# A third attention rebuilt around groups of four key tiles, in a four-layer gated cross-attention kernel

## Chip, core and metric

The kernel is one launch on one core of a Trainium2 chip. The metric is the device time of that launch in microseconds (us). A core has five engines that run side by side, each taking its own instructions in the order in which they are written: TensorE (PE in the profile, its weight loads PEld), VectorE (DVE), ScalarE (ACT), GpSimd (POOL), and SyncE (SP), which here only issues DMAs. They wait for each other through semaphores.

## The reference

Four layers act on a stream x of 8 x 256 = 2048 tokens of 128 numbers; each adds a gated cross attention to a context of 2048 tokens of 96 numbers, and then a gated feed-forward part. The change concerns the attention of the third layer. It has 8 heads of 128, and it attends over all 2048 context tokens at once, whatever sequence they belong to:

```python
qh = _split_heads(jnp.einsum('bnq,qi->bni', x, Wq))
kh = _split_heads(jnp.einsum('bmc,ci->bmi', context, Wk))
vh = _split_heads(jnp.einsum('bmc,ci->bmi', context, Wv))
sim = jnp.einsum('hid,hjd->hij', qh, kh) * SCALE
mean = jnp.mean(sim, axis=-1, keepdims=True)
sim = (sim - mean) * ATTN_MATRIX_SCALE + mean
attn = jax.nn.softmax(sim, axis=-1)
out = jnp.einsum('hij,hjd->hid', attn, vh)
...
x = x + jnp.tanh(g_xattn[2]) * _L2_xattn_ref(_layernorm(x, axis=-1), ctx_768, ...)
```

Subtracting the mean changes nothing under the softmax, so the factor 1.5 is folded into the scale.

## The kernel before, in words

Each stage is a block of instruction lists, one for each engine, written out by hand; the order of a list is the order in which that engine works. The third attention is `attention_wide`.

**Folding.** The key weights are multiplied into the query weights (`A`, 128 x 96 for each head) and the output weights into the value weights (`C`, 96 x 128), in `prepare`. Queries, keys and values therefore all live in the 96 dimensions of the context. Numbers that need more than fp16 are held as an fp16 "high" and an fp16 "low" part, and a product is three fp16 matmuls: high by high, high by low, low by high.

**Blocks and units.** A block `b` is one head and 512 queries: 8 heads x 4 query blocks = 32 blocks. A unit `n` is two key tiles of 128 context tokens: 8 units to a block (`u` counts them), 256 in all.

**One unit.** TensorE writes two tiles of scores (128 keys x 512 queries) into two PSUM banks: for each, a matmul with the keys `K1` (L1244), one with `K2` (L1245), and one with the 33 rows of `K3` (L1249), which adds the last low parts and the negative maximum; the two L1249 use different rows of the array and run together. Four banks hold the scores of two units. ScalarE takes the exponential twice, as fp32 `p` (L1340) and as fp16 `p_hi` (L1342). VectorE subtracts one half, GpSimd the other, to give `p_lo` (L1439, L1391). TensorE then adds the weighted context to the sums U in two banks (`UB` and `UB + 1`): 8 matmuls of 194 columns with `p_hi` (L1266), 8 of 97 with `p_lo` (L1269); column 97 of the context is one, so that U carries the softmax's denominator.

**The maxima.** Each query's maximum comes from fp16 scores: 16 matmuls to a block (L1217) and 16 reductions on VectorE (L1427). They are done two blocks ahead, two to a unit, and they share one PSUM bank, `MAXB`: each such matmul waits until VectorE has reduced the one before.

**Jobs.** Once to a block come: the queries three blocks ahead (L1201 to L1203 on TensorE, copied out by ScalarE at L1326, the low part subtracted by VectorE at L1418, then four DMAs); the row of maxima (four matmuls L1227, a copy on ScalarE L1330, a DMA); the sums U of the block before (copied to SBUF by ScalarE and VectorE, their two halves added by GpSimd, turned by TensorE at L1280, copied by ScalarE at L1358, multiplied with `C` in fp32 at L1288); and the division by the denominator while the output is added to x (L1462). These jobs share one bank, `JOB`.

The second and the fourth layer's attention (`attention_pairs`) take the exponential once, copy its fp16 part from SBUF on ScalarE, and leave all low parts to GpSimd.

Of the kernel before, what the change touches and what calls it, by code (L numbers as in the profile page):

```python
# [28 lines left out]
P = 128  # L29
D = 128  # L30
# [58 lines left out]
def persistent(nc, ctx):  # L89
# [16 lines left out]
    M.C = sb("C", [DC, LAYERS[2].H, D], F32)  # L106
# [41 lines left out]
def prepare(nc, M, d):  # L148

    with ExitStack() as ctx:  # L150
# [41 lines left out]
        with nc.Block() as block:  # L192
# [13 lines left out]
            def _(act):  # L206
# [20 lines left out]
                for g, (h, kind) in enumerate(groups):  # L227
                    if kind == "A":
                        act.wait_ge(prod, g + 1)
                        nc.scalar.activation(  # L230
                            M.A_hi[:, h:h + 4, :], M.ps[:, g % 6, 0:4 * DC].rearrange("p (h w) -> p h w", h=4),
                            ACT.Copy, scale=QS * L2.scale).then_inc(a_hi, 1)
                for n in (1, 3):
# [85 lines left out]
            def _(dve):  # L319
# [20 lines left out]
                na = 0  # L340
                for g, (h, kind) in enumerate(groups):
                    dve.wait_ge(prod, g + 1)
                    if kind == "A":
                        na += 1
                        dve.wait_ge(a_hi, na)
# [3 lines left out]
                    else:  # L349
                        nc.vector.tensor_scalar(  # L350
                            M.C[:, h:h + 4, :], M.ps[0:DC, g % 6, :].rearrange("p (h w) -> p h w", h=4),
                            M.gate[0:DC, 2:3], None, ALU.mult).then_inc(evac, 1)
# [751 lines left out]
def attention_wide(nc, M, layer):  # L1104
    L = LAYERS[layer]
    NB = L.H * NQ
    UQ = NT // 2
    NU = NB * UQ
    JOB, MAXB, UB = 6, 7, 4
    VW = DA + 1  # L1110
    MAXS = NT
    ps, A_hi, A_lo, C = M.ps, M.A_hi, M.A_lo, M.C

    with ExitStack() as ctx:
# [13 lines left out]
        p_hi = sb("p_hi", [P, 3, 2 * QB], F16)  # L1128
        p_lo = sb("p_lo", [P, 3, 2 * QB], F16)
        mpart = sb("max_part", [P, 2, MAXS], F32)  # L1130
        nmax = sb("neg_max", [P, 2, TQ], F16)
        UE = sb("u_parts", [P, 2, TQ, 2 * VW], F32)
        us = sb("u_sum", [P, 2, TQ, DC], F32)
        UT = sb("u_turned", [DC, 2, QB], F32)
        rden = sb("rden", [P, 2, TQ, 1], F32)

        ones_set, keys_loaded = sem("ones_set"), sem("keys_loaded")
# [4 lines left out]
        r_ready, r_done = sem("max_row_ready"), sem("max_row_done")  # L1142
        st_ready, p_done, hi_done = sem("scores_ready"), sem("p_done"), sem("p_hi_done")
        lo_a, lo_b, av_done = sem("p_lo_first_done"), sem("p_lo_second_done"), sem("av_done")
        ue_a, ue_b, us_done = sem("u_first_done"), sem("u_second_done"), sem("u_sum_done")
        t_ready, t_done, o_ready = sem("u_turned_ready"), sem("u_turned_done"), sem("o_ready")
        rden_done, o_done = sem("rden_done"), sem("o_done")
# [4 lines left out]
        def is_unit(n):  # L1152
            return 0 <= n < NU

        bias_added = sem("bias_added")
        with nc.Block() as block:
            @block.sync
            def _(sp):
# [3 lines left out]
                sp.dma_start(K2[64:P, :], M.ct_lo[0:64, :]).then_inc(keys_loaded, 16)  # L1162
                for r in (0, 64):
# [11 lines left out]
                def double(b):  # L1175
# [3 lines left out]
                    sp.dma_start(S3[64:97, c, :], S3[0:33, c, :]).then_inc(doubled[c], 16)  # L1179
# [11 lines left out]
            def _(pe):  # L1191
                def query(b):
                    h, qb = divmod(b, NQ)
# [11 lines left out]
                def max_scores(b, k):  # L1205
# [4 lines left out]
                    bank = MAXB  # L1210
                    if b < 2:
                        bank = (UB + 1, MAXB)[k % 2]
                        if step >= 2:
                            pe.wait_ge(m_done, step - 1)
                    else:
                        pe.wait_ge(m_done, step)
                    nc.tensor.matmul(ps[:, bank, :], S1[0:DC, b % 4, t * P:(t + 1) * P],  # L1217
# [3 lines left out]
                def max_row(b):  # L1221
                    pe.wait_ge(n_done, b + 1)
                    pe.wait_ge(q_done, min(b + 2, NB) if b else 3)
                    if b >= 3:
                        pe.wait_ge(o_done, 2 * (b - 2))
                    for t in range(TQ):
# [1489 lines left out]
```

## Time and profile before

| | before |
|---|---|
| median of 3 runs (lowest to highest) | 2306.45 us (2303.5 to 2310.02) |
| the profiled execution's own time | 2305.2 us |
| its span, first to last instruction | 2303.2 us |
| third attention, first query matmul to last addition | 791.4 to 1645.2 us |
| engines' busy share of the whole span: PE, DVE, ACT, POOL | 80%, 67%, 56%, 36% |

The profile is one execution; its time lies 1.25 us below the median. A row's time counts from the span's start. Busy time of PE overstates its work, since a matmul's row runs on while the next has begun: the distance from the start of one matmul to the start of the next is what it costs when nothing waits.

### The profile page before, as it was taken

To read this page: it belongs to the slowest core of one execution; us is meant where nothing else is said; L and a number is where in the kernel's file an instruction comes from. 1 tells how busy PE (TensorE), PEld (TensorE's weight loads), DVE (VectorE), ACT (ScalarE), POOL (GpSimd) and SP (SyncE) were. 2 spreads that over 40 slices of the span, in tenths; PEclk is the share of its full clock that TensorE was granted. 3 is DMA by queue.
4 is the path that set the end of the run, shared out by engine and by line. 5 is a ranking of instruction groups with operands and counts; after the bars stand their busy time and mean duration, and the time that the engine had idled before them with its cause. 6 is when DMAs were issued, how large, how long until landed. Compare 5 with 4: busy or idle time off the path is not lost. (4 is left out here: it accounts for less than half of the span.)

```text
span 2303.2 us, 52729 instructions
## 1 busy us (share of the span) xinstructions
PE 1837.0 (80%) x20185; PEld 1249.8 (54%) x20185; DVE 1553.0 (67%) x2981; ACT 1289.3 (56%) x1775; POOL 824.6 (36%) x775
## 2 busy tenths in 40 slices
PE   1799448898839499999999999999737658998497
PEld 1344236777727245555555555555526547777454
DVE  3767366676654477788778777887525466767588
ACT  2367216777634156666666666667425447777221
POOL 1100005555432323444444444444352335555210
PEclk9789769999959689999999999999758879999699
DMA  5401100000040200000000000000121010000000
GB/s 163 75 7 11 23 0 2 2 3 2 2 149 22 57 6 12 11 9 10 11 12 9 9 10 13 10 9 7 56 79 42 21 38 3 3 2 3 8 17 26
DMA packets 95327, 54.81 MB, mean 24 GB/s; under 512 B 43517, under 2 KB 88808, under 8 KB 94998
## 3 DMA queue, kind: packets, MB, share of 16 engines
q1 hardware_dynamic: 86900, 42.51, 7.7%
q0 software_dynamic: 3584, 6.36, 0.9%
q10 hardware_dynamic: 4610, 2.71, 0.5%
q8 instruction: 162, 2.65, 0.5%
q14 instruction: 71, 0.58, 0.1%
HBM read 30.16 MB, written 13.75 MB: 19 GB/s over the span
## 5 line engine op out<-in xcount | busy, mean ns | idle before, releaser
L1391 POOL TENSOR_TENSOR aw_p_lo<-aw_p,aw_p_hi 128x512 f16<-128x512 f32 x256 | 303.0, 1184 | 495.6 <-ACT aw_p_hi L1342 495.5
L1340 ACT ACTIVATE aw_p<-ps 128x1024 f32<-128x1024 f32 x256 | 262.2, 1024 | 260.7 <-PE ps L1249 260.7
L1427 DVE TENSOR_REDUCE aw_max_part<-ps 128x1 f32<-128x512 f32 x512 | 349.8, 686 | 77.4 <-PE ps L1217 74.5
L847 POOL TENSOR_TENSOR ap_p_lo<-ap_p,ap_p_hi 128x512 f16<-128x512 f32 x256 | 291.2, 1159 | 256.8 <-ACT ap_p_hi L994 166.6
L1266 PE MATMUL ps<-ctx_hi_lo,aw_p_hi 128*128 128x194 f16 x2048 | 290.8, 247 | 1.1 <-DVE aw_p_lo L1439 0.7
L1439 DVE TENSOR_TENSOR aw_p_lo<-aw_p,aw_p_hi 128x512 f16<-128x512 f32 x256 | 267.3, 1044 | 22.4 <-ACT aw_p_hi L1342 22.4
L1269 PE MATMUL ps<-ctx_hi_lo,aw_p_lo 128*128 128x97 f16 x2048 | 279.5, 207 | 0.0
L1342 ACT ACTIVATE aw_p_hi<-ps 128x1024 f16<-128x1024 f32 x256 | 260.5, 1018 | 0.0
L1217 PE MATMUL ps<-ctxT_hi,aw_queries 96*128 96x512 f16 x512 | 204.1, 400 | 36.2 <-DVE aw_max_part L1427 35.7
L1269 PEld LDWEIGHTS ps<-ctx_hi_lo,aw_p_lo 128*128 128x128 f16 x2048 | 200.4, 98 | 26.2
L1266 PEld LDWEIGHTS ps<-ctx_hi_lo,aw_p_hi 128*128 128x128 f16 x2048 | 199.7, 98 | 4.7 <-issue 3.7
L1062 DVE TENSOR_TENSOR ap_qk_lo<-ps,ap_qk_hi 128x512 f16<-128x512 f32 x128 | 88.6, 692 | 162.7 <-ACT ap_qk_hi L1006 162.7
L1244 PE MATMUL ps<-aw_queries,aw_keys 128*128 128x512 f16 x512 | 194.9, 381 | 0.0
L1245 PE MATMUL ps<-aw_queries,aw_keys 128*128 128x512 f16 x512 | 194.4, 380 | 0.0
L987 ACT ACTIVATE ap_p<-ps 128x1024 f32<-128x1024 f32 x128 | 131.1, 1024 | 88.7 <-PE ps L868 88.7
L1054 DVE TENSOR_REDUCE ap_neg_max<-ps 128x4 f16<-128x1024 f32 x128 | 156.0, 1219 | 2.4 <-PE ps L881 2.4
L994 ACT ACTIVATE ap_p_hi<-ap_p 128x1024 f16<-128x1024 f32 x128 | 135.3, 1057 | 4.1
L463 POOL TENSOR_TENSOR ln_rstd<-ln_var_eps,neg_half 128x8 f32<-128x8 f32 x12 | 20.3, 1690 | 312.6 <-DVE ln_var_eps L445 277.7
L2252 POOL DMA_INDIRECT result_scratch<-sf_y,sf_token_at x64 | 63.8, 996 | 159.9 <-ACT sf_y L2442 145.3
L1217 PEld LDWEIGHTS ps<-ctxT_hi,aw_queries 96*128 96x128 f16 x512 | 49.7, 97 | 122.2 <-DVE aw_max_part L1427 60.6
L930 PE MATMUL ps<-ap_v_hi,ap_p_hi 128*128 128x65 f16 x1024 | 106.5, 195 | 0.0
L932 PE MATMUL ps<-ap_v_lo,ap_p_hi 128*128 128x64 f16 x1024 | 106.4, 193 | 0.0
(414 smaller groups left out, 4956.5 us busy)
## 6 DMA issues: line engine op xcount, KB each, us to landing
sf_weights_raw<-in_L_w SPq DMA_DIRECT2D x24, 256.0 KB, 3.7
slot_scratch<-at_empty_rows SPq DMA_DIRECT2D x16, 260.0 KB
sf_fetched<-slot_scratch SPq DMA_DIRECT2D x16, 260.0 KB, 2.9
sf_weights_raw<-in_L_w SPq DMA_DIRECT2D x8, 512.0 KB, 3.7
x_norm<-result_scratch SPq DMA_DIRECT2D x8, 256.0 KB, 4.1
aw_queries<-aw_queries SPq DMA_DIRECT2D x32, 64.0 KB, 1.9
aw_queries<-aw_q_lo SPq DMA_DIRECT2D x32, 64.0 KB, 2.0
raw<-in_L_q SPq DMA_DIRECT2D x3, 512.0 KB, 12.7
```

The source lines that it names most:

```text
L847: nc.gpsimd.tensor_tensor(p_lo[:, i % 2, h, :], p[:, i % 2, h, :], p_hi[:, i % 2, h, :], ALU.subtract).then_inc(lo_done, 1)
L1054: nc.vector.tensor_reduce(NM[:, i % 2, :].rearrange("p (h r) -> p h r", h=2)[:, :, 0:2], ps[:, MB:MB + 2, :].rearrange("p h (t k) -> p h t ...
L1217: nc.tensor.matmul(ps[:, bank, :], S1[0:DC, b % 4, t * P:(t + 1) * P], M.ct_hi[0:DC, kb * QB:(kb + 1) * QB], start=True, stop=True).then_i ...
L1244: nc.tensor.matmul(o, K1[:, ks], S1[:, c, :], start=True, stop=False)
L1245: nc.tensor.matmul(o, K2[:, ks], S2[:, c, :], start=False, stop=False)
L1266: nc.tensor.matmul(ps[:, bank, at:at + 2 * VW - 2], p_hi[:, n % 3, cols], M.cv[:, kt, 0:2 * VW - 2], start=kt == 0 and t % 2 == 0, stop=False,
L1269: ins = nc.tensor.matmul(ps[:, bank, at:at + DA], p_lo[:, n % 3, cols], M.cv[:, kt, 0:DA], start=False, stop=kt == NT - 1, skip_group_chec ...
L1340: nc.scalar.activation(p[:, n % 2, :].rearrange("p (b q) -> p b q", b=2), s, ACT.Exp, scale=1.0 / QS).then_inc(p_done, 1)
L1342: nc.scalar.activation(p_hi[:, n % 3, :].rearrange("p (b q) -> p b q", b=2), s, ACT.Exp, scale=1.0 / QS).then_inc(hi_done, 1)
L1391: nc.gpsimd.tensor_tensor(p_lo[:, n % 3, QB:], p[:, n % 2, QB:], p_hi[:, n % 3, QB:], ALU.subtract).then_inc(lo_b, 1)
L1427: nc.vector.tensor_reduce(mpart[:, b % 2, k:k + 1], ps[:, bank, :], AX.X, ALU.max).then_inc(m_done, 1)
L1439: nc.vector.tensor_tensor(p_lo[:, n % 3, 0:QB], p[:, n % 2, 0:QB], p_hi[:, n % 3, 0:QB], ALU.subtract).then_inc(lo_a, 1)
```

## The change

`attention_wide` is written anew on all engines; the names of steps are kept where they do the same.

- A unit is still two key tiles, but TensorE's work is in groups `g` of four key tiles (two units): 4 groups to a block. The scores of one group fill all four banks. The `K1` and `K2` matmuls of the next group are in two halves (`scores_full`), each behind the exponential that frees its two banks; then follow its four matmuls with 36 rows of `K3` (`scores_rest`). The two units of the group before are weighted behind that.
- ScalarE takes the exponential once and copies `p_hi` from `p` in SBUF. GpSimd subtracts both halves of `p_lo`. VectorE does none.
- Both parts of the weighted context go into the same 97 columns of one bank: 24 matmuls of 97, 96 and 97 columns to a unit in place of 16 of 194 and 97.
- VectorE divides U while copying it from PSUM (`scaled`); TensorE turns the quotient; ScalarE copies it as fp16 high part and VectorE subtracts the low part (`turned`, new on VectorE); three fp16 matmuls a tile with `C_hi` and `C_lo` replace the fp32 ones and sum over the heads in a bank of their own (`YB`), so the addition to x comes once for each 512 queries. The blocks run over heads first. GpSimd no longer adds halves.
- The four rows of maxima come from one matmul, and VectorE writes them (`max_rows`), each nonzero for its own 128 queries.
- Only the first block's maxima are computed ahead of the loop; those of the second and third are done in block 0, two at a time.

```diff
--- before.py
+++ after.py
...
+    H = LAYERS[layer].H
+    NB = H * NQ
+    UG = NT // 4
+    NG = NB * UG
+    UB, YB, JOB, MAXB = 4, 5, 6, 7
...
+        def maxima(b, u, at):
+            if b == 0:
+                k = 8 * (u % 2) + 2 * at
+                return [(1 + u // 2, k), (1 + u // 2, k + 1)]
+            return [(b + 2, 4 * u + at)] if is_block(b + 2) else []
+
+        def max_bank(b, k):
+            return (YB, MAXB)[k % 2] if b < 3 else MAXB
...
+                    if b >= 3:
                         pe.wait_ge(m_done, step)
...
+                    elif step >= 2:
+                        pe.wait_ge(m_done, step - 1)
...
+                def scores_full(g, half):
+                    b, u = divmod(g, UG)
...
+                    if g >= 1:
+                        pe.wait_ge(exp_done, 2 * g - 1 + half)
+                    for i in (2 * half, 2 * half + 1):
+                        o, ks = ps[:, i, :], slice((4 * u + i) * P, (4 * u + i + 1) * P)
                         nc.tensor.matmul(o, K1[:, ks], S1[:, c, :], start=True, stop=False)
                         nc.tensor.matmul(o, K2[:, ks], S2[:, c, :], start=False, stop=False)
+
+                def scores_rest(g):
+                    b, u = divmod(g, UG)
+                    for i in range(4):
+                        ks = slice((4 * u + i) * P, (4 * u + i + 1) * P)
+                        rows = slice(64 * (i % 2), 64 * (i % 2) + XR)
+                        ins = nc.tensor.matmul(ps[:, i, :], K3[rows, ks], S3[rows, b % 4, :], start=False, stop=True)
+                        if i % 2:
+                            ins.then_inc(st_ready, 1)
...
+                        kt = 4 * u + 2 * half + i
+                        pe.wait_ge(lo_done, 2 * n + i + 1)
                         for t in range(TQ):
...
+                            o, cols = ps[:, UB, t * VW:t * VW + DA], slice(i * QB + t * P, i * QB + (t + 1) * P)
+                            nc.tensor.matmul(o, p_hi[:, n % 4, cols], M.cv[:, kt, 0:DA], start=kt + t == 0,
+                                             stop=False, skip_group_check=True)
+                            nc.tensor.matmul(o[:, 0:DC], p_hi[:, n % 4, cols], M.cv[:, kt, VW:VW + DC], start=False,
+                                             stop=False, skip_group_check=True)
+                            ins = nc.tensor.matmul(o, p_lo[:, n % 4, cols], M.cv[:, kt, 0:DA], start=False,
+                                                   stop=kt == NT - 1, skip_group_check=True)
...
+                for k in range(MAXS):
+                    max_scores(0, k)
+                pe.wait_ge(set_up, 3)
+                max_rows(0)
+                scores_full(0, 0)
+                scores_full(0, 1)
+                scores_rest(0)
                 for b in range(NB):
...
+                    for u in range(UG):
+                        g = UG * b + u
+                        some_maxima(b, u, 0)
+                        if is_group(g + 1):
+                            scores_full(g + 1, 0)
+                        some_maxima(b, u, 1)
+                        if is_group(g + 1):
+                            scores_full(g + 1, 1)
+                            scores_rest(g + 1)
+                        some_maxima(b, u, 2)
+                        if u == (0 if b else 2) and is_block(b + 1):
+                            max_rows(b + 1)
+                        weighted(2 * g)
+                        some_maxima(b, u, 3)
+                        weighted(2 * g + 1)
+                        if u == 1 and is_block(b - 1):
                             turn(b - 1)
...
+                        if u == 2 and is_block(b + 3):
                             query(b + 3)
...
+                        if u == 3 and is_block(b - 1):
                             project(b - 1)
...
+                        act.wait_ge(lo_done, 2 * n - 2)
...
+                def highs(n):
+                    act.wait_ge(exp_done, n + 1)
+                    if n >= 4:
+                        act.wait_ge(av_done, n - 3)
+                    nc.scalar.activation(p_hi[:, n % 4, :], p[:, n % 2, :], ACT.Copy).then_inc(hi_done, 1)
...
+                    nc.scalar.activation(UT_hi[:, b % 2, :], ps[0:DC, JOB, :], ACT.Copy).then_inc(thi_done, 1)
...
+                        if is_group(g + 1):
+                            for n in (2 * g + 2, 2 * g + 3):
+                                exps(n)
+                                highs(n)
+                        if u == 1 and is_block(b - 1):
                             turned(b - 1)
...
+                        if u == 2 and is_block(b + 3):
                             query(b + 3)
...
+                for n in range(2 * NG):
+                    pool.wait_ge(exp_done, n + 1)
                     pool.wait_ge(hi_done, n + 1)
+                    if n >= 4:
+                        pool.wait_ge(av_done, n - 3)
+                    for i in range(2):
+                        cols = slice(i * QB, (i + 1) * QB)
+                        nc.gpsimd.tensor_tensor(p_lo[:, n % 4, cols], p[:, n % 2, cols], p_hi[:, n % 4, cols],
+                                                ALU.subtract).then_inc(lo_done, 1)
...
+                    nc.vector.reciprocal(rden[:, b % 2], v[:, :, DC:DA]).then_inc(rden_done, 1)
...
+                    nc.vector.tensor_tensor(us[:, b % 2], v[:, :, 0:DC], rden[:, b % 2].to_broadcast([P, TQ, DC]),
+                                            ALU.mult).then_inc(us_done, 1)
...
+                def turned(b):
...
+                    nc.vector.tensor_tensor(UT_lo[:, b % 2, :], ps[0:DC, JOB, :], UT_hi[:, b % 2, :], ALU.subtract
+                                            ).then_inc(t_done, 1)
...
+                    for u in range(UG):
                         if u == 0 and is_block(b - 1):
...
+                            scaled(b - 1)
+                        some_maxima(b, u, 0)
+                        some_maxima(b, u, 1)
+                        some_maxima(b, u, 2)
+                        if u == (0 if b else 2) and is_block(b + 1):
+                            max_rows(b + 1)
+                        some_maxima(b, u, 3)
+                        if u == 1 and is_block(b - 1):
+                            turned(b - 1)
+                        if u == 2 and is_block(b + 3):
                             query(b + 3)
...
+                        if u == 3 and is_block(b - 1) and (b - 1) % H == H - 1:
+                            add((b - 1) // H)
...
```

On ScalarE, in each block, the two job copies (`aw_u_turned`, the sums turned; `aw_queries`, the queries) stood before the change between pairs of one unit each:

```order
L1358 ACTIVATE aw_u_turned<-ps 96x512
L1340 ACTIVATE aw_p<-ps 128x1024
L1342 ACTIVATE aw_p_hi<-ps 128x1024
L1326 ACTIVATE aw_queries<-ps 96x512
L1340 ACTIVATE aw_p<-ps 128x1024
L1342 ACTIVATE aw_p_hi<-ps 128x1024
```

and they stand now behind the four instructions of a whole group:

```order
L1358 ACTIVATE aw_p<-ps 128x1024
L1365 ACTIVATE aw_p_hi<-aw_p 128x1024
L1358 ACTIVATE aw_p<-ps 128x1024
L1365 ACTIVATE aw_p_hi<-aw_p 128x1024
L1371 ACTIVATE aw_u_turned_hi<-ps 96x512
L1358 ACTIVATE aw_p<-ps 128x1024
L1365 ACTIVATE aw_p_hi<-aw_p 128x1024
L1358 ACTIVATE aw_p<-ps 128x1024
L1365 ACTIVATE aw_p_hi<-aw_p 128x1024
L1351 ACTIVATE aw_queries<-ps 96x512
```

The copy of the sums and that of the queries moved from behind one unit's two exponentials to behind two exponentials and two copies.

On VectorE, around the low part of the queries (`aw_q_lo`), a block had reductions of maxima (`aw_max_part`) and subtractions (`aw_p_lo`):

```order
L1439 TENSOR_TENSOR aw_p_lo<-aw_p,aw_p_hi 128x512
L1427 TENSOR_REDUCE aw_max_part<-ps 128x1
L1418 TENSOR_TENSOR aw_q_lo<-ps,aw_queries 96x512
L1427 TENSOR_REDUCE aw_max_part<-ps 128x1
L1439 TENSOR_TENSOR aw_p_lo<-aw_p,aw_p_hi 128x512
L1427 TENSOR_REDUCE aw_max_part<-ps 128x1 x2
L1439 TENSOR_TENSOR aw_p_lo<-aw_p,aw_p_hi 128x512
L1427 TENSOR_REDUCE aw_max_part<-ps 128x1
L1462 SCALAR_TENSOR_TENSOR x_res<-ps,aw_rden,x_res 128x128 x2
```

Now a block has, from its first group on:

```order
L1422 TENSOR_REDUCE aw_max_part<-ps 128x1 x3
L1436 TENSOR_TENSOR aw_queries<-ps,aw_own_tile 4x512
L1422 TENSOR_REDUCE aw_max_part<-ps 128x1 x5
L1453 TENSOR_TENSOR aw_u_turned_lo<-ps,aw_u_turned_hi 96x512
L1422 TENSOR_REDUCE aw_max_part<-ps 128x1 x4
L1415 TENSOR_TENSOR aw_q_lo<-ps,aw_queries 96x512
L1422 TENSOR_REDUCE aw_max_part<-ps 128x1 x4
```

The subtractions for `aw_p_lo` are gone, and a second instruction that waits for ScalarE, the low part of the turned sums (`aw_u_turned_lo`), stands between the last maximum of one group and the first of the next.

On TensorE, one unit's scores before, ahead of its weighted matmuls (which follow the last row):

```order
L1217 MATMUL ps<-ctxT_hi,aw_queries 128x512
L1244 MATMUL ps<-aw_queries,aw_keys 128x512
L1245 MATMUL ps<-aw_queries,aw_keys 128x512
L1244 MATMUL ps<-aw_queries,aw_keys 128x512
L1245 MATMUL ps<-aw_queries,aw_keys 128x512
L1249 MATMUL ps<-aw_queries,aw_keys 128x512 x2
L1217 MATMUL ps<-ctxT_hi,aw_queries 128x512
```

and one group's scores now, in a block with no job in between (the weighted matmuls follow the last row):

```order
L1229 MATMUL ps<-ctxT_hi,aw_queries 128x512
L1252 MATMUL ps<-aw_queries,aw_keys 128x512
L1253 MATMUL ps<-aw_queries,aw_keys 128x512
L1252 MATMUL ps<-aw_queries,aw_keys 128x512
L1253 MATMUL ps<-aw_queries,aw_keys 128x512
L1229 MATMUL ps<-ctxT_hi,aw_queries 128x512
L1252 MATMUL ps<-aw_queries,aw_keys 128x512
L1253 MATMUL ps<-aw_queries,aw_keys 128x512
L1252 MATMUL ps<-aw_queries,aw_keys 128x512
L1253 MATMUL ps<-aw_queries,aw_keys 128x512
L1260 MATMUL ps<-aw_queries,aw_keys 128x512 x4
L1229 MATMUL ps<-ctxT_hi,aw_queries 128x512
```

The row-limited matmuls (L1249, now L1260) come four at once in place of two at a time, and a matmul for a maximum (L1217, now L1229) stands between the two halves of the scores.

## Rows read from the trace of the kernel before

**Rows 1.** Windows, third attention: busy us by engine; clock, DMA share, GB/s.
```profile
1200.00:1400.00 200.00, 191.16 (x1632) 115.05 (x1630) 159.03 (x250) 135.26 (x154) 81.43 (x70) 1.00 0.04 10
```

**Rows 2.** Timeline, third attention, units u=2 and u=3 of a block, named instructions.
```profile
1222.67 0.60 PE L1280 MATMUL ps<-ident,aw_u_sum 128*96 128x128 f32 x4
...
1223.11 0.38 PE L1217 MATMUL ps<-ctxT_hi,aw_queries 96*128 96x512 f16 x1
...
1223.53 0.69 DVE L1427 TENSOR_REDUCE aw_max_part<-ps 128x1 f32<-128x512 f32 x1 [0.92 <-PE ps L1217]
...
1224.29 0.39 PE L1249 MATMUL ps<-aw_queries,aw_keys 33*128 33x512 f16 x2
...
1224.61 0.39 PE L1217 MATMUL ps<-ctxT_hi,aw_queries 96*128 96x512 f16 x1
...
1225.85 0.38 PE L1201 MATMUL ps<-x_normT_hi,A_hi 128*96 128x512 f16 x1
...
1226.50 0.38 PE L1217 MATMUL ps<-ctxT_hi,aw_queries 96*128 96x512 f16 x1
...
1226.70 0.59 ACT L1326 ACTIVATE aw_queries<-ps 96x512 f16<-96x512 f32 x1
...
1227.33 0.69 DVE L1418 TENSOR_TENSOR aw_q_lo<-ps,aw_queries 96x512 f16<-96x512 f32 x1 [1.47 <-ACT aw_queries L1326]
...
1227.68 0.39 PE L1249 MATMUL ps<-aw_queries,aw_keys 33*128 33x512 f16 x2
...
1227.94 0.68 DVE L1427 TENSOR_REDUCE aw_max_part<-ps 128x1 f32<-128x512 f32 x1
1228.11 1.02 ACT L1340 ACTIVATE aw_p<-ps 128x1024 f32<-128x1024 f32 x1 [0.82 <-PE ps L1249]
...
1228.67 0.39 PE L1217 MATMUL ps<-ctxT_hi,aw_queries 96*128 96x512 f16 x1 [0.60 <-DVE aw_max_part L1427]
```

**Rows 3.** Timeline, third attention, the first query copy inside the loop over blocks.
```profile
841.06 0.59 ACT L1326 ACTIVATE aw_queries<-ps 96x512 f16<-96x512 f32 x1
```

**Rows 4.** Source view of line 1326: ns min/median/max, first and last start.
```profile
L1326 ACT ACTIVATE aw_queries<-ps x32: 593/594/594, 793.0 to 1562.1; 96x512 f16<-96x512 f32 x32
```

**Rows 5.** Timeline, second layer's attention in pairs, first and last of 24 matmuls.
```profile
420.34 0.19 PE L930 MATMUL ps<-ap_v_hi,ap_p_hi 128*128 128x65 f16 x1
...
421.03 0.19 PE L934 MATMUL ps<-ap_v_hi,ap_p_lo 128*128 128x65 f16 x1
```

**Rows 6.** Timeline, second layer's attention in pairs, ScalarE and GpSimd.
```profile
419.80 1.06 ACT L994 ACTIVATE ap_p_hi<-ap_p 128x1024 f16<-128x1024 f32 x1
...
420.76 0.26 ACT L1000 ACTIVATE ap_max_rows<-ps 128x128 f16<-128x128 f32 x1
...
420.99 2.27 POOL L847 TENSOR_TENSOR ap_p_lo<-ap_p,ap_p_hi 128x512 f16<-128x512 f32 x2 [2.69 <-ACT ap_p_hi L994]
...
422.25 1.02 ACT L987 ACTIVATE ap_p<-ps 128x1024 f32<-128x1024 f32 x1 [0.26 <-PE ps L868]
...
423.30 1.06 ACT L994 ACTIVATE ap_p_hi<-ap_p 128x1024 f16<-128x1024 f32 x1
```

**Rows 7.** Timeline, start of the third attention.
```profile
813.20 11.05 DVE L1427 TENSOR_REDUCE aw_max_part<-ps 128x1 f32<-128x512 f32 x16 [1.22 <-PE ps L1217]
```

**Rows 8.** Timeline, end of the third attention.
```profile
1644.12 1.12 DVE L1462 SCALAR_TENSOR_TENSOR x_res<-ps,aw_rden,x_res 128x128 f32<-128x128 f32 x4 [4.63 <-PE ps L1288]
```

**Rows 9.** Timeline, third feed-forward layer, TensorE after two of its waits.
```profile
1788.19 0.23 PE L2356 MATMUL ps<-sf_weights,sf_hidden_hi 128*128 x1 [2.00 <-DVE sf_hidden_lo L2615]
...
1798.96 0.23 PE L2356 MATMUL ps<-sf_weights,sf_hidden_hi 128*128 x1 [2.00 <-DVE sf_hidden_lo L2615]
```

**Rows 10.** Windows of that layer, columns as in the first group.
```profile
1788.00:1792.00 4.00, 3.81 (x44) 3.04 (x44) 2.68 (x7) 1.22 (x3) 0.98 (x1) 1.00 0.10 33
1800.00:1804.00 4.00, 4.00 (x42) 3.84 (x41) 1.57 (x4) 2.44 (x5) 0.00 (x0) 0.59 0.08 23
```

**Rows 11.** Timeline, third attention without maxima (block 31), GpSimd.
```profile
1621.01 1.67 POOL L1391 TENSOR_TENSOR aw_p_lo<-aw_p,aw_p_hi 128x512 f16<-128x512 f32 x1 [0.64 <-ACT aw_p_hi L1342]
```

More of the change, by code:

```diff
@@ L1218, in max_scores, with max_rows @@
+                    nc.tensor.matmul(ps[:, max_bank(b, k), :], S1[0:DC, b % 4, t * P:(t + 1) * P],
                                      M.ct_hi[0:DC, kb * QB:(kb + 1) * QB], start=True, stop=True
                                      ).then_inc(m_ready, 1)
-                def max_row(b):
+                def max_rows(b):
                     pe.wait_ge(n_done, b + 1)
[L1223 to L1226, printed above, removed]
-                        ins = nc.tensor.matmul(ps[0:1, JOB, t * P:(t + 1) * P], nmax[:, b % 2, t:t + 1],
-                                               M.ident16[:], start=True, stop=True)
-                    ins.then_inc(r_ready, 1)
@@ L1231, in scores @@
-                def scores(n):
-                    b, u = divmod(n, UQ)
+                    pe.wait_ge(q_done, min(b + 2, NB) if b >= 2 else 3)
+                    nc.tensor.matmul(ps[0:XR, JOB, 0:P], nmax[:, b % 2, :], M.ident16[:], start=True, stop=True
+                                     ).then_inc(r_ready, 1)
+                def scores_full(g, half):
+                    b, u = divmod(g, UG)
                     c = b % 4
-                    if n == 0:
+                    if g == 0:
@@ L1467, in _, with some_maxima @@
+                def some_maxima(b, u, at):
+                    for bb, k in maxima(b, u, at):
+                        largest(bb, k)
                 for b in range(3):
                     query(b)
-                for b in range(2):
-                    for k in range(MAXS):
-                        largest(b, k)
-                    neg_max(b)
-                lows(0)
+                dve.wait_ge(set_up, 3)
+                for k in range(MAXS):
+                    largest(0, k)
+                max_rows(0)
@@ L1474, in _ @@
                 for b in range(NB):
[L1475 to L1476 removed]
+                    for u in range(UG):
                         if u == 0 and is_block(b - 1):
[L1478 to L1494 removed]
@@ L1495, in _ @@
-                u_second(NB - 1)
-                denominators(NB - 1)
-                for half in range(2):
-                    add(NB - 1, half)
+                            scaled(b - 1)
[7 more added lines that the diff above has]
+                            turned(b - 1)
```

305 lines of the change are left out of this document (100 added, 205 removed).

## The prediction

> **What bounds the kernel now.** I read the windows of the third attention first. In a steady stretch of 200 us TensorE is busy 191 us, at a granted clock of 1.00, the 2.4 GHz level; VectorE 159, ScalarE 135, GpSimd 81 [rows 1]. TensorE is the bound there. The copies of the queries come once to a block: 841.06 is the first in the loop, 1562.1 the last of 29 [rows 3, 4], so a block costs (1562.1 − 841.06) / 28 = 25.75 us, and 32 of them make nearly the whole 850 us of this attention. All else is small beside what the change does to one block.
>
> The timeline of a unit then shows the prices. A matmul of 512 columns costs 0.22 (three of the query's lie between 1225.85 and 1226.50, 0.65); a pair of the row-limited ones 0.32 to the next matmul (1224.29 to 1224.61); the weighted sums of a unit 1.24 − 0.22 = 1.02 (1224.61 to 1225.85, less the maximum's matmul); the turn 0.44 (1222.67 to 1223.11) [rows 2]. The timeline shows one thing more: the single bank of the maxima ties TensorE to VectorE, and VectorE's list ties it to ScalarE. At the query job ScalarE copies at 1226.70, VectorE takes the low part 0.63 later, the next reduction 0.61 behind that, and TensorE's next maximum 0.73 behind that, having waited 0.60 [rows 2]. Chain from ScalarE's copy to TensorE: 0.63 + 0.61 + 0.73 = 1.97.
>
> **The change, part by part.** Call R the start of the first row-limited matmul of a group; a slot is R to the next R, four to a block.
>
> *TensorE's own work in a slot.* Two pairs of row-limited matmuls: 0.22 + 0.32 = 0.54 (first pair, then second). The weighted sums of a unit have 2320 columns in 24 matmuls against 2328 in 16; in the second layer 24 matmuls of about 65 columns start within 0.69 + 0.03 = 0.72 us [rows 5], so the number of matmuls is no limit and the price lies between 1.02 and 1.08; I take 1.04. Up to the end of the slot's weighting: 0.54 + 0.22 + 1.04 + 0.22 + 1.04 = 3.06. Then maximum, half the scores, and from the next maximum to R 1.18 (1223.11 to 1224.29 [rows 2], the same instructions): 0.22 + 0.87 + 1.18 = 2.27. Between those two maxima VectorE's reduction must fit: 0.42 + 0.73 = 1.15 [rows 2] against 1.09, a wait of 0.06. Slot: 5.39. One slot also has the new projection, 12 matmuls of 128 columns, 12 × 0.055 (a quarter of 0.22) = 0.66: 6.05; the division of the sums on VectorE falls in the next slot, beside that work, 0.06 more: 5.45. With the turn 5.83, with the query 6.04. Sum if TensorE sets all four: 23.37, that is 2.38 below today.
>
> *The two job slots.* ScalarE's list now serves four instructions, two exponentials and two copies, before it comes to the copy of the turned sums or of the queries. The first exponential starts 0.43 after R (1227.68 to 1228.11 [rows 2]). An exponential and its copy from SBUF cost 1.05 and 0.96 in the second layer (422.25 to 423.30; 419.80 to 420.76) [rows 6]: four take 4.02. Behind the job's copy VectorE stands for it in its list, with the next group's first reduction queued behind; the second maximum of that group waits for this reduction in the one bank, and all of the next scores wait behind that matmul. So R to R is 0.43 + 4.02 + 1.97 + 1.18 = 7.60 in each of these two slots. TensorE arrives at the waiting matmul at R + 3.06 + 1.09 + 0.44 = 4.59 (turn) or 4.80 (query), and goes on at 6.42: waits of about 1.8 and 1.6 us. Before, the same wait was 0.60, since ScalarE came to the copy behind one unit only, and VectorE's turned low part did not exist.
>
> *The block.* 7.60 + 7.60 + 6.05 + 5.45 = 26.70 against 25.75: +0.95, × 28 blocks = +26.6.
>
> *What goes away elsewhere.* VectorE's subtractions and GpSimd's addition of halves: neither engine was the bound [rows 1], so nothing by itself. GpSimd's two subtractions cost 2.27 a unit in the second layer and begin 0.13 after the copy [rows 6]; four groups of 4.54 make 18.2 of 26.7, and the second unit's first half is there before TensorE asks for it, so I cost it at nothing; the cover is the rest of the slot.
>
> *Start and end.* The second block's 16 reductions (11.05 us [rows 7]) no longer stand ahead of the loop: −8, since the new matmul and copy of the rows take part of it. Block 0 then makes 16 more maxima beside its own work: +4. Net −4 (0 to −8). The last two blocks have no maxima and no such chain; ScalarE and GpSimd alternate there: +1 (0 to +3). At the end the fp32 projection and four additions, a wait of 4.63 and 1.12 [rows 8], become fp16 matmuls and one addition for each 512 queries: −2 (0 to −3). The extra fp16 parts of `C` are made in `prepare`, beside the load of the weights: nothing, or +1 if that cover is gone.
>
> *Sum.* +26.6 − 4 + 1 − 2 = +21.6; on the profiled 2305.2 that is 2326.8, and 1.25 more for the median of the runs: **2328**. Bounds of the likeliest case: four instructions on ScalarE at 3.76 (each 0.10 less than its row's duration of 1.02 or 1.06, as 1.06 against 0.96 shows for one [rows 6]) take 0.26 from both job slots, −14.6, and with the low ends of start and end 2308; at their full durations, 4.16, +7.8, the weighting at 1.08 in the two other slots, +4.5, and the high ends +8: 2348.
>
> **The rivals.** *TensorE's list sets the block (faster).* If ScalarE's four instructions and the chain behind them end before TensorE arrives, the block is 23.37: 28 × −2.38 = −66.6, and −5: about 2235. It needs a job slot under about 6.0 where I have 7.60; equal to before is a job slot of 7.12. For it speaks that these prices of ScalarE come from another stage; against it that the order in the lists is fixed and the exponential alone has 1.02 in this attention too [rows 2]. Chance 0.12.
>
> *The clock falls in the new waits (slower still).* The feed-forward layer has waits of TensorE of 2.00 us: after one the clock was 1.00 in a window of 4 us, after the other 0.59 [rows 9, 10]. There the clock falls in some and not in others, and my two waits a block are shorter by 0.2 to 0.4. A 0.59 means that about 3.3 of 4 us ran at the 1.2 GHz level, the work of 1.65 us lost; part of it falls into the next wait. With one fall to a block +1.2 to +1.65, × 28 = +34 to +46: about 2368. [...] Chance 0.14.
>
> *GpSimd becomes the bound.* In a block without maxima one low part took 1.67 [rows 11]. At that price eight units need 8 × 3.34 = 26.7, all of the forecast block, and the slots without a job, at 5.4, wait for it: about +1 a block, +28, 2356. Against it stand the two halves in 2.27 [rows 6]. The Trainium skill ("GPSIMD Engine Reference") says that GpSimd shares its SBUF interface with VectorE where VectorE reads two SBUF inputs. VectorE's subtraction of `p_hi` from `p` was of that kind and is gone; no run here yet shows GpSimd without it in this attention. Chance 0.06.
>
> *The cost and the gain cancel.* A job slot of 7.1 to 7.3, by a quicker ScalarE or a shorter chain, gives a block of 25.7 to 26.1 and about 2305 to 2313. Chance 0.08.
>
> **How the numbers follow.** The likeliest case, 2308 to 2348 about 2328, has 0.60. A measurement of this kernel tells 0.3% from no change, 7 us, so "same" is 2299.5 to 2313.4. Faster is the first rival, 0.12. Same is the cancelling, 0.08, and the low edge of the likeliest, 0.03. Slower is the rest, 0.77. The range for 8 in 10 leaves out the faster rival and the clock's upper part: 2300 to 2375.
>
> **What the changed profile would show.** Right: ScalarE's copy of the turned sums and of the queries directly behind the `p_hi` copy of a group's second unit; VectorE's `aw_u_turned_lo` and `aw_q_lo` waiting on ScalarE, and the first reduction of the next group behind each; TensorE waiting on `aw_max_part` for about 1.6 to 1.8 us twice a block, some 60 times; copies of the queries 26.7 us apart; the clock at 1.00; exponential and copy about 2.0 a unit. Wrong on the fast side: these waits short and the copies 23.4 to 25 apart. Wrong on the slow side: a clock below 0.95 in the steady windows, or `aw_p_lo` as what TensorE's weighting waits for.

## The result, and the profile after

The changed kernel takes 2341.24 us (median of 4 runs, 2338.82 to 2344.85) against 2306.94 for the kernel before (4 runs, one more than in the table above): a ratio of 1.015, 95% interval 1.0131 to 1.017. It is slower by 34 us. The profiled execution has a span of 2339.1 us, 35.9 above the span before.

The windows of the third attention, columns as in [rows 1]:

```profile
1200.00:1400.00 200.00, 177.35 (x2017) 106.67 (x2017) 102.51 (x165) 124.29 (x130) 131.28 (x118) 0.99 0.04 11
```

TensorE is busy 177 of 200 us where it was 191 [rows 1]: it stands idle for 23 us, 14 more than before. No other engine comes near: VectorE fell to 103, GpSimd rose to 131. So TensorE waits for something. The timeline of one block says for what (named instructions; the value in brackets is the idle time ahead and what ended it):

```profile
1194.81 1.02 ACT L1358 ACTIVATE aw_p<-ps 128x1024 f32<-128x1024 f32 x1 [3.00 <-PE ps L1260]
...
1198.83 0.57 ACT L1351 ACTIVATE aw_queries<-ps 96x512 f16<-96x512 f32 x1
...
1199.43 0.69 DVE L1415 TENSOR_TENSOR aw_q_lo<-ps,aw_queries 96x512 f16<-96x512 f32 x1 [2.13 <-ACT aw_queries L1351]
...
1200.04 0.68 DVE L1422 TENSOR_REDUCE aw_max_part<-ps 128x1 f32<-128x512 f32 x1
...
1200.78 0.39 PE L1229 MATMUL ps<-ctxT_hi,aw_queries 96*128 96x512 f16 x1 [1.42 <-DVE aw_max_part L1422]
...
1201.96 0.60 PE L1260 MATMUL ps<-aw_queries,aw_keys 36*128 36x512 f16 x4
...
1202.39 1.02 ACT L1358 ACTIVATE aw_p<-ps 128x1024 f32<-128x1024 f32 x1 [2.99 <-PE ps L1260]
...
1208.57 1.03 ACT L1358 ACTIVATE aw_p<-ps 128x1024 f32<-128x1024 f32 x1 [2.07 <-PE ps L1260]
...
1208.68 0.39 PE L1229 MATMUL ps<-ctxT_hi,aw_queries 96*128 96x512 f16 x1
...
1209.00 0.23 PE L1236 MATMUL ps<-ident,aw_neg_max 128*36 128x128 f16 x1
...
1209.16 0.22 PE L1274 MATMUL ps<-ctx_hi_lo,aw_p_hi 128*128 128x97 f16 x1
...
1214.28 1.03 ACT L1358 ACTIVATE aw_p<-ps 128x1024 f32<-128x1024 f32 x1 [1.59 <-PE ps L1260]
...
1221.87 1.02 ACT L1358 ACTIVATE aw_p<-ps 128x1024 f32<-128x1024 f32 x1 [3.00 <-PE ps L1260]
```

Read it from the left end of the chain. ScalarE starts a group at 1194.81 and comes to the copy of the queries at 1198.83, after four instructions and without any idle time. VectorE has stood 2.13 us in its list for that copy; the reduction at 1200.04 had its input long before and only then gets its turn. TensorE, with 1.42 us of idle time, gets its maximum at 1200.78, and the group's row-limited matmuls come at 1201.96, 1.18 later. The group's first exponentials, 1194.81, 1202.39, 1208.57, 1214.28 and 1221.87, give the four slots of a block: 7.58, 6.18, 5.71 and 7.59, in sum 27.06.

TensorE's waits between 900 and 1600 us have one cause (us in total, times, longest):

```profile
PE ps L1229 <- DVE aw_max_part L1422: 79.3, 54, 1.6
```

The source view of the copy of the queries (ns min/median/max, first and last start), its first copy in the loop, and the last addition, from the timeline, give the length of the whole:

```profile
L1351 ACT ACTIVATE aw_queries<-ps x32: 573/575/593, 794.4 to 1609.1; 96x512 f16<-96x512 f32 x32
```

```profile
842.89 0.59 ACT L1351 ACTIVATE aw_queries<-ps 96x512 f16<-96x512 f32 x1
...
1685.54 0.75 DVE L1460 SCALAR_TENSOR_TENSOR x_res<-ps,gate_c,x_res 128x512 f32<-128x512 f32 x1 [0.94 <-PE ps L1305]
```

From the first copy in the loop to the last: 1609.1 − 842.9 = 766.2, against 721.0 [rows 3, 4]: +45.2. From the first copy of all to the first in the loop: 48.5 against 48.1, +0.4. From the last to the end of the attention at 1686.3: 77.2 against 83.1 [rows 4, 8], −5.9. What lies ahead of the first copy got 1.4 longer, what lies behind the attention 5.2 shorter; these lie in stages that the change does not touch, and no run here tells why. Sum: +45.2 + 0.4 − 5.9 + 1.4 − 5.2 = +35.9.

### The profile page after: what moved, and what is told of

Its sections match the earlier page's. It is cut to its first block and busy times, and to the rows that moved or that the text cites. A ratio compares the mean times of both kernels' runs of the same rounds, so it can differ in the third digit from the quotient of the medians.

```text
span 2339.1 us, 56102 instructions
## 1 busy us (share of the span) xinstructions
PE 1813.7 (78%) x22265; PEld 1234.6 (53%) x22265; DVE 1339.4 (57%) x2666; ACT 1278.4 (55%) x1713; POOL 1055.5 (45%) x1000
## 5 line engine op out<-in xcount | busy, mean ns | idle before, releaser
L1406 POOL TENSOR_TENSOR aw_p_lo<-aw_p,aw_p_hi 128x512 f16<-128x512 f32 x512 | 575.8, 1155 | 305.1 <-issue 280.6
L1274 PE MATMUL ps<-ctx_hi_lo,aw_p_hi 128*128 128x97 f16 x2048 | 294.0, 208 | 3.2 <-POOL aw_p_lo L1406 3.1
L1276 PE MATMUL ps<-ctx_hi_lo,aw_p_hi 128*128 128x96 f16 x2048 | 293.2, 209 | 0.0
L1278 PE MATMUL ps<-ctx_hi_lo,aw_p_lo 128*128 128x97 f16 x2048 | 292.5, 206 | 0.0
L1365 ACT ACTIVATE aw_p_hi<-aw_p 128x1024 f16<-128x1024 f32 x256 | 270.5, 1057 | 8.1
L1229 PE MATMUL ps<-ctxT_hi,aw_queries 96*128 96x512 f16 x512 | 200.6, 396 | 92.2 <-DVE aw_max_part L1422 91.9
L1276 PEld LDWEIGHTS ps<-ctx_hi_lo,aw_p_hi 128*128 128x128 f16 x2048 | 200.4, 98 | 26.4 <-issue 2.2
L1274 PEld LDWEIGHTS ps<-ctx_hi_lo,aw_p_hi 128*128 128x128 f16 x2048 | 198.7, 97 | 9.4 <-POOL aw_p_lo L1406 5.5
L1229 PEld LDWEIGHTS ps<-ctxT_hi,aw_queries 96*128 96x128 f16 x512 | 49.2, 97 | 212.4 <-DVE aw_max_part L1422 157.1
```

The lines of the kernel that those rows point to most:

```text
L1229: nc.tensor.matmul(ps[:, max_bank(b, k), :], S1[0:DC, b % 4, t * P:(t + 1) * P], M.ct_hi[0:DC, kb * QB:(kb + 1) * QB], start=True, stop=Tr ...
L1274: nc.tensor.matmul(o, p_hi[:, n % 4, cols], M.cv[:, kt, 0:DA], start=kt + t == 0, stop=False, skip_group_check=True)
L1276: nc.tensor.matmul(o[:, 0:DC], p_hi[:, n % 4, cols], M.cv[:, kt, VW:VW + DC], start=False, stop=False, skip_group_check=True)
L1278: ins = nc.tensor.matmul(o, p_lo[:, n % 4, cols], M.cv[:, kt, 0:DA], start=False, stop=kt == NT - 1, skip_group_check=True)
L1365: nc.scalar.activation(p_hi[:, n % 4, :], p[:, n % 2, :], ACT.Copy).then_inc(hi_done, 1)
L1406: nc.gpsimd.tensor_tensor(p_lo[:, n % 4, cols], p[:, n % 2, cols], p_hi[:, n % 4, cols], ALU.subtract).then_inc(lo_done, 1)
```

## The experiments

My theory after the result was that of the prediction: TensorE stands at the second maximum of a group, because VectorE's first reduction is queued behind a low part that waits for ScalarE's list. The rivals were that ScalarE's copies and GpSimd's low parts set the length of a slot, that a wait taken from one place comes back at another (the jobs' bank, the scores' banks), and that the total work of ScalarE counts, not its place. All outputs are computed in full in every kernel below. Each ratio is to runs of the kernel before taken beside the experiment; their median lay between 2304.79 and 2306.36, so times of different experiments compare to within some 2 us.

### VectorE's two low parts behind the second reduction

In VectorE's list, `turned` and `query` move behind the next group's first two reductions, that is by half a group:

```diff
                         some_maxima(b, u, 1)
+                        if u == 2 and is_block(b - 1):
+                            turned(b - 1)
+                        if u == 3 and is_block(b + 3):
+                            query(b + 3)
                         some_maxima(b, u, 2)
...
                         some_maxima(b, u, 3)
-                        if u == 1 and is_block(b - 1):
-                            turned(b - 1)
-                        if u == 2 and is_block(b + 3):
-                            query(b + 3)
```

> VectorE takes the low parts of the turned sums and of the queries behind the second reduction of the next group, not ahead of its first; nothing else changes. My theory (TensorE stands at its second maximum of a group, because the reduction of the first is queued behind a low part that waits for ScalarE): both job slots shrink from 7.59 to about 5.9 and 6.1, the block from 27.06 to about 23.9, 28 x -3.2 = -88, and the four falls of the clock that follow such a wait go too, -4: about 2248 us, no wait of TensorE over 0.5 us in a steady block. Rival, the jobs' bank: the low part comes later, so the query's matmuls wait for the bank and the gain is about half: 2295. Rival, the copies on ScalarE and the low parts on GpSimd set the slot: the waits turn up at the weighting, within 10 us of 2341.

Measured: 2245.67 us, ratio to the kernel before 0.974 (0.9724 to 0.9756), where 2248 was forecast. No multiplication, copy or reduction is added or taken away, and the kernel is 95.6 us faster than the changed one. The windows:

```profile
1200.00:1400.00 200.00, 198.96 (x2321) 120.86 (x2318) 116.62 (x186) 143.79 (x152) 149.16 (x133) 1.00 0.05 12
```

TensorE is busy 199 of 200, and the timeline of the query's job shows why:

```profile
1227.01 0.57 ACT L1351 ACTIVATE aw_queries<-ps 96x512 f16<-96x512 f32 x1
...
1227.89 0.69 DVE L1422 TENSOR_REDUCE aw_max_part<-ps 128x1 f32<-128x512 f32 x1 [0.48 <-PE ps L1229]
1228.50 0.68 DVE L1415 TENSOR_TENSOR aw_q_lo<-ps,aw_queries 96x512 f16<-96x512 f32 x1
...
1228.65 0.61 PE L1260 MATMUL ps<-aw_queries,aw_keys 36*128 36x512 f16 x4
```

ScalarE's copy stands where it stood, behind four instructions. But the reduction at 1227.89 now waits only for its matmul, and the low part comes behind it, with its input ready. The copies are 23.86 apart (1203.15, then 1227.01).

### Each of the two alone

The first kernel moves only `turned`, the second only `query`, by the same lines.

> Only the low part of the turned sums moves behind the second reduction of the next group; that of the queries stays. My theory: that slot goes from 7.59 to 5.9, the query's stays at 7.58; block 25.4, 28 x -1.7 = -47, and the falls of the clock, which all followed the turn's wait of 1.63, go: about 2290. Rival, the wait is one for both jobs and moves to the one that is left: block unchanged, within 10 us of 2341.

> Only the low part of the queries moves behind the second reduction of the next group. My theory: the query's slot goes from 7.58 to 6.1, the turn's stays at 7.59; block 25.6, 28 x -1.48 = -41: about 2300, with the clock's falls behind the turn's wait still there. Rival, the wait moves to the other job: within 10 us of 2341.

Measured: 2287.77 (ratio 0.9924, 0.9899 to 0.9949) and 2295.75 (0.996, 0.9946 to 0.9975). The waits of TensorE from 900 to 1500 us, of the first and of the second:

```profile
PE ps L1229 <- DVE aw_max_part L1422: 35.8, 26, 1.4
```

```profile
PE ps L1229 <- DVE aw_max_part L1422: 40.7, 26, 1.6
```

In each the wait of the other job is left, at its old length, and nowhere else does one appear. The two gains, 53.5 and 45.5, add up to 99.0, both moves together gave 95.6; the runs of the first kernel alone spread by 11 us. So the waits are two, and within that spread they are independent. The second kernel is 4 us faster than forecast: I expected the falls of the clock behind the wait of the turned sums to stay, and none of its 29 waits of about 1.63 us was followed by one.

### ScalarE's two copies between the units

```diff
-                            for n in (2 * g + 2, 2 * g + 3):
-                                exps(n)
-                                highs(n)
+                            exps(2 * g + 2)
+                            highs(2 * g + 2)
                         if u == 1 and is_block(b - 1):
                             turned(b - 1)
                         if u == 2 and is_block(b + 3):
                             query(b + 3)
+                        if is_group(g + 1):
+                            exps(2 * g + 3)
+                            highs(2 * g + 3)
```

> VectorE's order stays as in the changed kernel; ScalarE takes the two job copies between the two units of a group and not behind both. My theory: the copy then waits for TensorE's turn or query (R + 3.6, R + 3.8 with R the first row-limited matmul) and not for four instructions (R + 4.45), so the job slots are 3.6 + 1.97 + 1.18 = 6.75 and 6.95 in place of 7.59: block 25.6, 28 x -1.48 = -41: about 2299, TensorE's waits at the maximum about 0.8 us. Rival, ScalarE's stall pushes the second unit's exponential into the next scores: the wait moves to the scores' bank, block 26.5 to 27, 2325 to 2341. Rival, ScalarE's place does not matter, VectorE's does: 2341.

Measured: 2306.88 (ratio 1.001, 1.0 to 1.0019). ScalarE's timeline over the slot of the turned sums:

```profile
1197.22 1.02 ACT L1358 ACTIVATE aw_p<-ps 128x1024 f32<-128x1024 f32 x1 [1.59 <-PE ps L1260]
...
1200.51 0.59 ACT L1371 ACTIVATE aw_u_turned_hi<-ps 96x512 f16<-96x512 f32 x1 [1.18 <-PE ps L1289]
...
1204.10 1.02 ACT L1358 ACTIVATE aw_p<-ps 128x1024 f32<-128x1024 f32 x1 [0.99 <-PE ps L1260]
```

The copy now waits for TensorE's turn, as forecast, but comes 3.29 after the first exponential, at R + 3.72 and not R + 3.6; the slot is 6.88 where 6.75 was expected, the block 25.86 where 25.6 was (copies of the queries at 1207.60 and 1233.46). 28 times that 0.26 is 7 of the 8 us by which the forecast of 2299 missed. The rival that the wait moves to the scores' bank (2325 to 2341) falls. ScalarE's place matters, then; but changing VectorE's place takes the whole wait away, and ScalarE's only a part, since VectorE's low part, though its input comes earlier, still stands ahead of the reduction.

### One more copy on ScalarE, in three places

```diff
                                 exps(n)
                                 highs(n)
+                            if u in (1, 2):
+                                nc.scalar.activation(spare[:], p[:, 1, 0:QB], ACT.Copy)
                         if u == 1 and is_block(b - 1):
```

The second kernel has `(0, 3)` in place of `(1, 2)`: as many copies, in the slots without a job copy. The third has `(1, 2)` on top of the two moves on VectorE.

> The changed kernel with one more copy on ScalarE (128 x 512 from SBUF, into a tile that nobody reads), behind the four instructions of a group and ahead of the job's copy, in the two job slots of each block. My theory: the copy, about 0.5 us (half of the 0.96 of 1024 columns; 0.57 at most), delays the job's copy and so the whole slot: 2 x 0.5 x 28 to 31 = +28 to +35, about 2372. The waits of TensorE grow to about 2.1 and 1.9; were the clock to fall behind each of them, 1.1 more a block, up to 2405. Rival, ScalarE is not on the path of these slots (VectorE's or GpSimd's work is): no change from 2341.

> The same extra copies, as many of them, in the two slots that have no job copy. My theory: ScalarE is done at R + 4.45 there and the slots last 5.71 and 6.18, so 0.5 more is hidden: 2341, no change within 0.3%. Rival, ScalarE's total work or its share of SBUF counts: +28, as in the job slots: 2370.

> The extra copies in the job slots, in the kernel that has VectorE's two low parts behind the second reduction. My theory: nothing waits for the job's copy at that point any more, ScalarE is done at about R + 5.5 and the next exponential comes at R + 6.3: no change from 2246, within 0.3%. Rival, ScalarE is a bound by itself once the wait is gone: +28, 2274.

Measured: 2400.1 (1.0406, 1.0388 to 1.0423), 2340.02 (1.0143, 1.0126 to 1.016), 2240.47 (0.972, 0.9695 to 0.9744). The same added work costs 59 us in one pair of slots and nothing in the other pair, and nothing in the first pair once VectorE's order is mended (2240.47 against 2245.67, with runs from 2236.81 to 2247.45). ScalarE's total work is not the cause; its place ahead of the job's copy is. In the first kernel the added copy costs 0.52:

```profile
1213.44 0.61 ACT L1387 ACTIVATE aw_spare<-aw_p 128x512 f16<-128x512 f32 x1
1213.96 0.57 ACT L1372 ACTIVATE aw_u_turned_hi<-ps 96x512 f16<-96x512 f32 x1
```

Twice 0.52 in 29 blocks is 30 of the 59. The rest is the clock. Two windows of that kernel, each from the end of a wait of 2.15 on (columns as in [rows 1]):

```profile
1215.92:1221.92 6.00, 6.00 (x67) 3.55 (x67) 2.07 (x3) 4.33 (x5) 2.39 (x3) 1.00 0.01 3
1245.54:1251.54 6.00, 6.00 (x60) 3.16 (x61) 2.07 (x3) 3.05 (x4) 1.11 (x2) 0.72 0.01 3
```

Counted over the attention, 28 of 40 waits of 1.94 to 2.15 us were followed by such a fall. The 28 blocks from the first wait of 2.15 to the last (865.85 to 1685.61) take 33 us more than 28 blocks of 28.10, the length of one without a fall (1187.81 to 1215.91). Three of these 33 are the addition to x, explained further below; 30 are the clock, against 4.4 in the changed kernel, so 26 more. 30 + 26 = 56 of the 59.

### The small waits that are left

On top of the two moves, TensorE takes the second maximum of a group one matmul later, and VectorE the addition to x behind the second reduction of the next group:

```diff
                         nc.tensor.matmul(o, K1[:, ks], S1[:, c, :], start=True, stop=False)
+                        if between and i == 2:
+                            between()
                         nc.tensor.matmul(o, K2[:, ks], S2[:, c, :], start=False, stop=False)
...
-                        some_maxima(b, u, 1)
                         if is_group(g + 1):
-                            scores_full(g + 1, 1)
+                            scores_full(g + 1, 1, lambda: some_maxima(b, u, 1))
                             scores_rest(g + 1)
...
+                        if u == 0 and b >= 2 and (b - 2) % H == H - 1:
+                            add((b - 2) // H)
...
-                        if u == 3 and is_block(b - 1) and (b - 1) % H == H - 1:
-                            add((b - 1) // H)
```

> The kernel with VectorE's two low parts behind the second reduction, and two further steps: the second maximum of a group stands one matmul later (between the K1 and K2 matmuls of the third key tile), and the addition to x, once in eight blocks, is taken behind the second reduction of the next group. My theory, TensorE's list sets the block at 23.86: the small waits at the second maximum (0.07 to 0.14 a slot, the matmul chain 1.09 against 1.15 or more) go, -0.37 a block, -10; the three waits of 1.04 behind the addition go, -3: about 2233. Rival, the wait moves to the third maximum or the time was the switch of row groups: 2243 to 2246, only the addition's 3.

Measured: 2232.82 (ratio 0.9673, 0.9651 to 0.9695), the fastest of all. The windows:

```profile
1200.00:1400.00 200.00, 200.00 (x2374) 126.08 (x2373) 119.98 (x190) 146.43 (x154) 153.50 (x137) 1.00 0.05 12
```

TensorE has no idle time left in this stretch; the block is 23.42 (copies of the queries at 1197.65 and 1221.07). In the steady blocks TensorE's own work is now the bound.

### The kernel before with the same step

```diff
                             largest(b + 2, 2 * u)
+                        if u == 4 and is_block(b + 3):
+                            query(b + 3)
...
-                        if u == 3 and is_block(b + 3):
-                            query(b + 3)
```

> The kernel before, with one step moved: VectorE takes the low part of the queries behind the first reduction of the next unit, not ahead of it. My theory: the kernel before has the same chain, only shorter, since ScalarE comes to the copy behind one unit; its wait of 0.60 a block goes, 28 to 29 x -0.6 = -17: about 2289, still far above 2246 (the changed kernel with the same step), since TensorE's own list is longer there (25.75 - 0.6 a block against 23.86). Rival, VectorE is fuller in the kernel before (159 of 200 us), and the moved step delays its part of p_lo: no change, 2306. A second rival, the same order is all that parts the two kernels: 2246.

Measured: 2292.63 (ratio 0.993, 0.9912 to 0.9947). The waits of TensorE from 900 to 1500 us in the kernel before, and then in this one:

```profile
PE ps L1217 <- DVE aw_max_part L1427: 24.5, 48, 0.6
```

```profile
PE ps L1217 <- DVE aw_max_part L1427: 10.7, 25, 0.5
```

One of its two waits a block is gone, the one of 0.60; the block goes from 25.75 to 25.31 (copies at 1199.76 and 1225.07), −12 of the −14 measured. That is 0.44 and not the 0.60 of the forecast, and no run here tells what takes up the rest. So the kernel before had the same fault in small, and the rebuilt attention is worth 2292.6 − 2245.7 = 47 us where these steps are mended in both. The kernel before still has its other wait, 0.43 a block or 12 us in 28 blocks, which no experiment removes.

## Why the prediction came out as it did

**The direction and the mechanism were right.** ScalarE needed 4.02 for its four instructions (1194.81 to 1198.83), as worked out from another stage's rows [rows 6], and the job slots are 7.58 and 7.59 against 7.60. TensorE's waits read 1.63 and 1.42 where I had about 1.8 and 1.6: I counted from 0.22 after the start of the last matmul, the profile from the end of its row, 0.38 after it. The moves on VectorE and the added copies on ScalarE show each link of that chain: with VectorE's order mended the wait is gone, with ScalarE's changed it shrinks, with ScalarE longer it grows by the added copy and nowhere else.

**The sum was 13 us short, and three of its terms were too small or missing.** *The two other slots*: 6.18 and 5.71 against 6.05 and 5.45. In TensorE's list I left out the one matmul of the rows of maxima. The profile has the maximum at 1208.68, that matmul 0.32 later and the weighting another 0.16 later; without it the weighting follows a maximum after 0.22. So 0.26 a block, which is as much as that slot's miss. In the other slot the second maximum comes 1.24 behind the first where I had 1.15. I had put VectorE's division into the slot after the projection, but it falls into the same one:

```profile
1205.47 0.56 DVE L1446 TENSOR_TENSOR aw_u_scaled<-ps,aw_rden 128x384 f32<-128x384 f32 x1
...
1205.72 0.38 PE L1229 MATMUL ps<-ctxT_hi,aw_queries 96*128 96x512 f16 x1
...
1206.21 0.69 DVE L1422 TENSOR_REDUCE aw_max_part<-ps 128x1 f32<-128x512 f32 x1 [0.18 <-PE ps L1229]
...
1206.96 0.39 PE L1229 MATMUL ps<-ctxT_hi,aw_queries 96*128 96x512 f16 x1
```

The reduction starts 0.49 behind its matmul and not 0.42, but VectorE was done with the division 0.18 before; that the division delays it is not shown. Block 27.06 against 26.70, 10 us. *The addition to x* once in eight blocks: VectorE stands for the projection with the next reductions queued behind, and TensorE waits 1.04 behind that, three times, 3 us.

```profile
1069.54 0.75 DVE L1460 SCALAR_TENSOR_TENSOR x_res<-ps,gate_c,x_res 128x512 f32<-128x512 f32 x1 [0.83 <-PE ps L1305]
...
1071.62 0.39 PE L1229 MATMUL ps<-ctxT_hi,aw_queries 96*128 96x512 f16 x1 [1.04 <-DVE aw_max_part L1422]
```

It is the same fault a third time, and I had costed it at nothing; the experiment on the small waits moves it, and with it those waits. *The clock*: I gave its falls a chance of their own, as one to a block or none. The changed kernel has them in 4 of 28 blocks. The windows behind two equal waits of 1.63:

```profile
1220.25:1226.25 6.00, 6.00 (x60) 4.22 (x61) 2.07 (x3) 4.05 (x4) 2.90 (x3) 0.72 0.01 3
1248.40:1254.40 6.00, 6.00 (x67) 3.56 (x67) 2.07 (x3) 4.32 (x5) 2.90 (x3) 1.00 0.01 3
```

A block with a fall is 28.15 long, its neighbours 27.06 and 27.07 (copies of the turned sums at 1191.24, 1218.30, 1246.45, 1273.52): 1.1 each, 4.4 us. In sum 28 × 1.31 + 3 + 4.4 = 44 of the 45 us between the copies of the queries.

These three misses add up to 17 us. That the forecast came out only 13 low is in part luck: the stages that the change does not touch gave back 3.8, for which the sum had no term.

**Start and end were right together**: +0.4 − 5.9 = −5.5 against −4 + 1 − 2 = −5. Singly they are not to be compared, since the copy of the queries by which I measure stands later in its block than before.

**GpSimd did not become the bound.** The page's group of its low parts:

```profile
L1406 POOL TENSOR_TENSOR aw_p_lo<-aw_p,aw_p_hi 128x512 f16<-128x512 f32 x512 | 575.8, 1155 | 305.1 <-issue 280.6
```

1155 ns a piece, and TensorE's weighting hardly ever waits for it; the 1.67 of [rows 11] did not come back. The trace of the kernel before shows where it came from:

```profile
1217.56 1.16 POOL L1391 TENSOR_TENSOR aw_p_lo<-aw_p,aw_p_hi 128x512 f16<-128x512 f32 x1 [0.89 <-ACT aw_p_hi L1342]
...
1217.71 1.56 DVE L1439 TENSOR_TENSOR aw_p_lo<-aw_p,aw_p_hi 128x512 f16<-128x512 f32 x1
...
1620.96 0.69 DVE L1439 TENSOR_TENSOR aw_p_lo<-aw_p,aw_p_hi 128x512 f16<-128x512 f32 x1 [0.29 <-ACT aw_p_hi L1342]
```

Where the subtractions of the two engines overlap, the one that starts second is the longer. In 14 of 256 cases VectorE starts first, as at 1620.96, and GpSimd's takes 1.61 to 1.67; in 184 GpSimd starts first, as at 1217.56, keeps its 1.16, and VectorE's takes 0.80 to 1.56; in the 58 without overlap they take 1.16 and 0.68. With VectorE's subtractions gone, all 512 of GpSimd's take 1.14 to 1.17.

**The faster rival** put the block at 23.37 and the time at about 2235 if the job slots were no longer bound by the chain. With the two moves on VectorE the block is 23.86, with the small waits gone 23.42, and the time 2232.8. The price was about right, and the order of the lists decided against it; that it is as close as this is partly luck, since the 23.37 lacks the 0.26 of the matmul of the rows and holds 0.30 of small waits (five times 0.06), which are gone from the kernel with 23.42.

## What to carry to other kernels

An engine's list is a queue without overtaking: an instruction that waits for another engine holds up everything behind it (here VectorE stood 2.13 us for a copy, with a reduction behind it whose input was ready), so place it behind the work that a third engine is waiting for. When work is gathered into larger groups, look at what stands at the end of a group: it now waits for the whole group, and so does each list that waits for it. Count for each moved step the time at which its input can be there, and put it first where it no longer has to wait.

## What the runs showed of the hardware

The clock falls by no simple rule of the length of a single wait. In the changed kernel the 24 waits of 1.42 us led to no fall, and of 29 waits of about 1.63 us 4 did; with one more copy on ScalarE 10 of 11 waits of 1.94 and 18 of 29 waits of 2.14 to 2.15 did; and where the waits of 1.63 were the only long ones in a block (the kernel that moves only the query's low part) none of 29 was followed by one. The Trainium skill ("TensorE: Matmul & The Clock Gate", section "HAM oscillation — how this bites in real kernels") describes waits for DMAs, longer than any wait of TensorE in this loop, after each of which the next burst of matmuls begins at the low clock. By the trace some of the shorter waits here were followed by a fall too, and most of those in the changed kernel were not.

What a fall costs depends on the wait that comes next. In the changed kernel it is 1.1 us a block, since the wait behind it shrinks from 1.42 to 0.92:

```profile
1228.92 0.39 PE L1229 MATMUL ps<-ctxT_hi,aw_queries 96*128 96x512 f16 x1 [0.92 <-DVE aw_max_part L1422]
```

With one more copy on ScalarE a fall behind the second wait of a block, which no such wait follows for two slots, costs about 1.55 (894.47 to 924.12 is 29.65, against 28.10); behind the first it costs 0.5 to 1.3.
